# Swin block on eight cores: per-head query tiles filled by SyncE's DMAs instead of masked VectorE copies, scores in 64x64 tiles

## The chip, the cores and the metric

The kernel runs on all 8 cores of one Trainium2 chip, two of the 16 images on each; the cores exchange nothing. The metric is the device time of the slowest core in microseconds (us). TensorE does the matrix products (PE in the profile; PEld is its loading of the stationary operand), VectorE is DVE, ScalarE is ACT, GpSimd is POOL, and SyncE (SP) issues DMAs.

## The reference, cut to what matters

One shifted-window transformer block (192 channels, 6 heads of 32, windows of 7x7 = 49 tokens, hidden size 768) on images of 56x56:

```
xw  = windows(roll(layernorm(x), -3))           # (window, 49, 192)
q, k, v = split(xw @ qkv_w.T + qkv_b)           # 6 heads of 32
s   = (q / sqrt(32)) @ k.T + rpb + mask         # per window and head, 49 x 49
out = softmax(s) @ v @ proj_w.T + proj_b
x   = x + roll(unwindow(out), 3)
x   = x + gelu(layernorm(x) @ fc1_w.T + fc1_b) @ fc2_w.T + fc2_b
```

All is float32. The kernel does most products in float16 with each operand split in a high and a low half, so a product becomes three: high x high, high x low, low x high.

## The kernel before

A core's images are worked in 8 turns (the index s, t, u or m; `PAIRS` = 8). A turn is one row of 8 windows (`NW`) of both images: T = 392 tokens of each. The stages of `STEPS` follow one another for a turn: statistics and normalising in token layout, transposes to channels, queries and keys (`queries_keys`, `queries_keys_45`), values, scores, softmax, transposing the probabilities (`turn_probs`, then `probs_hi` on ACT and `probs_lo` on DVE), attending, projecting, the second normalising, `hidden` (fc1), `activate` and `hidden_lo` (POOL), `contract` (fc2) and `contracted`. Stages of neighbouring turns overlap.

The order of the instructions on each engine is not written out. `plan()` is a greedy list scheduler that runs when the kernel is built: from `STEPS` (engine, number of parts, length in ns, rank), `LENGTHS`, `TRANSFERS`, `ARRIVAL`, `NEEDS` and `AFTER` it takes, again and again, the part that can start soonest (a higher rank makes it wait a little), and gives each PSUM tile one of the 8 banks. Every engine then executes its own list in order; semaphores alone tie the engines together. A stage that stands late in an engine's list therefore waits for all that stands before it.

Queries come out of the matrix product with two heads of 32 channels under one another in each 64 partitions: tiles 0 and 1 hold four heads of one image each, tile 2 the last two heads of both images. ACT writes the high half of the queries, DVE the low half (`q_full[tile]`, 128 x 2 x 392 in float16). Then `spread_queries` on DVE makes `q_heads[tile]`, in which the queries of a window stand twice, 64 columns each (49 and 15 of padding): in the first copy the partitions of odd heads are multiplied by zero, in the second those of even heads. That is a `tensor_scalar` with a column of 0 and 1 from `HEAD_MASK`, two instructions for each of three tiles: 6 in a turn, 48 in all (L1152).

The scores of one window and two heads are then one matmul for each of the three products: the stationary operand is 64 partitions x 128 columns of `q_heads`, the moving one 64 x 49 of the keys, the result 128 x 49, head a in PSUM partitions 0 to 63 and head b in 64 to 127 (L673). A turn has 8 windows x 6 pairs of heads x 3 products = 144 such matmuls. The two of a round, `one` and `two`, lie in different partitions (0 to 63 and 64 to 127 of the array's rows).

SyncE issues all loads at the start and then, for each turn, a store of the result and the load of `xs` for the turn that is three later:

```
            for s in range(PAIRS):
                store(s)
                if s + X_TILES < PAIRS:
                    load_channels(s + X_TILES)
```

These are not in the planner's lists. A load waits for its slot's store to have landed.

Of the kernel before, what the change touches and what calls it, by code (L numbers as in the profile page):

```python
# [17 lines left out]
HD = C // HEADS  # L18
N = WS * WS
NP = 64  # L20
NW = W // WS
# [51 lines left out]
    "queries_keys_45_lo": ("dve", 2, 540, -75054), "spread_queries": ("dve", 3, 670, 31470),  # L73
# [18 lines left out]
    "contract": ("pe", 3 * HT, 500, 100847), "contracted": ("dve", 3, 480, 104785),  # L92
}
# [5 lines left out]
TRANSFERS = {"statistics_1": 3500, "shortcut": 7000}  # L99
# [54 lines left out]
    "shortcut": lambda s, i: [("contracted", 2, s - X_TILES)],  # L154
# [15 lines left out]
    "contracted": lambda s, i: [("contract", HT * i + HT - 1, s), ("add_fc2_bias", i // 2, s)],  # L170
}
# [45 lines left out]
def plan():  # L217
# [10 lines left out]
    order = {engine: [] for engine in ("pe", "act", "dve", "pool")}  # L228
    ends, free = {}, {engine: 0 for engine in order}
    waiting = {}  # L230
    for s in range(PAIRS):
        for step in STEPS:
            for i in range(STEPS[step][1]):
                waiting.setdefault((engine_of(step, i, s), step), []).append((step, i, s))
# [4 lines left out]
    def ready(step, i, s):  # L239
# [6 lines left out]
        for need in needs:  # L246
# [4 lines left out]
            at = max(at, ends[need] + HANDOVER + TRANSFERS.get(step, 0))  # L251
# [49 lines left out]
def swin_block(nc, x_tok, x_win, w_a, w_b, w_fc2, vectors, rpb, mask, ident, out):  # L301
# [3 lines left out]
    with ctx:  # L305
# [36 lines left out]
        q_heads = [sb(f"q_heads{i}", [128, 2, NW, 2, NP], f16) for i in range(3)]  # L342
# [59 lines left out]
        q_spread = sem("q_spread")  # L402
# [101 lines left out]
        def _(sp):  # L504
# [31 lines left out]
            for s in range(PAIRS):  # L536
                store(s)
                if s + X_TILES < PAIRS:
                    load_channels(s + X_TILES)
# [6 lines left out]
        def _(pe):  # L546
# [119 lines left out]
            def window_scores(t, n, w, product):  # L666
# [5 lines left out]
                queries = q_heads[tile][r, q_part, w].rearrange("p a n -> p (a n)")  # L672
                return nc.tensor.matmul(bank("s", n, t)[:, win], queries,  # L673
# [3 lines left out]
            def scores(t, i):  # L677
# [3 lines left out]
                if i % 2 == 0:  # L681
# [10 lines left out]
                    pe.wait_ge(q_spread, 3 * t + (1 if i == 0 else 3))  # L692
                    pe.wait_ge(qk_hi, 4 * t + (3 if i == 0 else 4))
                    pe.wait_ge(qk_lo, 4 * t + (3 if i == 0 else 4))
                for w in range(NPAIR * (i % 2), NPAIR * (i % 2) + NPAIR):
                    for product in range(3):
                        one = window_scores(t, first, w, product)
                        two = window_scores(t, second, w, product)
# [269 lines left out]
        def _(dve):  # L968
# [46 lines left out]
            def clear_pads():  # L1015
# [3 lines left out]
                for pads in q_heads:  # L1019
                    dve.memset(pads[:, :, :, :, N:NP], 0.0)  # L1020
# [123 lines left out]
            def spread_queries(t, tile):  # L1144

                if tile == 2:
                    dve.wait_ge(ql_lo, 2 * t + 1)
                else:
                    dve.wait_ge(qk_lo, 4 * t + tile + 1)
# [275 lines left out]
```

## Time and profile before

| | us |
|---|---|
| median of 3 runs | 468.82 (452.85, 468.82, 478.55) |
| the profiled execution: its own time | 451.72 |
| its span on the slowest core (core 3) | 449.9 |
| spans of the 8 cores | 443.1 to 449.9 |
| PE busy | 383.4 (85% of the span), 4720 matmuls |
| PEld busy | 240.2 (53%) |
| DVE busy | 355.5 (79%), 926 instructions |
| ACT busy | 300.6 (67%) |
| POOL busy | 280.7 (62%) |

All durations below come from the profiled execution. Busy time is the union of an engine's instructions; matmuls overlap one another, so a busy PE is not PE at its peak. The mean granted clock of core 3 is 0.924 of full speed. The 16 DMA engines moved 18.97 MB, 42 GB/s over the span.

### The profile page before, as it was taken

The numbers are of one execution on the slowest core, as the hardware profiler recorded it, in microseconds if no ns is written. First come the engines' busy times: TensorE is split into PE (matmuls) and PEld (weight loads), VectorE is DVE, ScalarE is ACT, GpSimd is POOL, SyncE is SP. The second block draws the span as 40 slices with busy tenths as digits, with TensorE's granted clock in tenths as the row PEclk, the third lists the DMA queues.
The fourth block names the chain that finished last, engine by engine and source line by source line (L and its number), as shares of the span: only waits on it lengthen the run. The fifth ranks groups of instructions, "written<-read, shape, count | busy, mean of one in ns | idle before, by whom it ended". The sixth has DMA issues, their size and how long they took to land.

```text
span 449.9 us, 12721 instructions; the slowest of 8 cores (443.1 to 449.9 us)
## 1 busy us (share of the span) xinstructions
PE 383.4 (85%) x4720; PEld 240.2 (53%) x4720; DVE 355.5 (79%) x926; ACT 300.6 (67%) x639; POOL 280.7 (62%) x349
## 2 busy tenths in 40 slices
PE   4995288396889799897989799898989898899996
PEld 2854246263566456563656446563665556565543
DVE  4499989999989968999589958998499948981701
ACT  0335284588856984597856975688847897489491
POOL 4976920657968585666938575667437298337671
PEclk9597589779989999898999989899989999999999
DMA  7941000100010200120020300011000300001011
GB/s 191 321 141 42 14 4 2 55 1 0 4 54 3 107 4 4 55 84 24 3 56 1 107 3 4 1 61 48 3 4 0 109 1 4 2 11 46 1 54 55
DMA packets 5515, 18.97 MB, mean 42 GB/s; under 512 B 704, under 2 KB 2112, under 8 KB 5456
## 3 DMA queue, kind: packets, MB, share of 16 engines
q1 hardware_dynamic: 4496, 14.15, 9.5%
q10 hardware_dynamic: 960, 4.02, 3.1%
q8 instruction: 39, 0.64, 0.6%
q14 instruction: 20, 0.16, 0.1%
HBM read 13.35 MB, written 4.82 MB: 40 GB/s over the span
## 4 chain that ended last, share of the span: by engine, by line
PE 34%; DVE 32%; ACT 14%; issue 9%; POOL 7%; DMA 2%; ACTq 0%; SPq 0%; DVEq 0%; POOLq 0%
PE ps L787 9%; PE ps L563 9%; DVE turned L1067 6%; PE ps L559 5%; ACT gelu L931 5%; DVE q_heads L1152 4%; ACT h_hi L931 4%; POOL h_lo L1308 2%; DVE row_sum L1193 2%; DVE stats L1034 2%; DMA stage_b<-in_w_b 2%; DVE logits L1174 2%; PE ps L613 2%; ACT turned L853 2%; POOL rstd L1259 2%
## 5 line engine op out<-in xcount | busy, mean ns | idle before, releaser
L1308 POOL TENSOR_TENSOR h_lo<-gelu,h_hi 128x392 f16<-128x392 f32 x96 | 88.9, 934 | 55.2 <-ACT h_hi L931 53.8
L1067 DVE TENSOR_TENSOR turned<-ps,turned 64x294 f16<-64x294 f32 x128 | 59.0, 461 | 24.5 <-ACT turned L853 22.4
L931 ACT ACTIVATE gelu<-ps,bias 128x392 f32<-128x392 f32 x96 | 60.5, 630 | 17.4 <-PE ps L563 17.3
L1259 POOL TENSOR_TENSOR rstd<-var,power_sb 98x4 f32<-98x4 f32 (+1 forms) x24 | 30.1, 1252 | 60.9 <-DVE less L1045 60.7
L931 ACT ACTIVATE h_hi<-ps,bias 128x392 f16<-128x392 f32 x96 | 61.0, 635 | 0.0
L853 ACT CAST turned<-ps 64x294 f16<-64x294 f32 x128 | 51.7, 404 | 11.3 <-PE ps L709 9.6
L1315 POOL TENSOR_TENSOR logits<-logits,row_max 128x392 f32<-128x392 f32 x48 | 40.3, 858 | 25.4 <-DVE row_max L1185 25.3
L787 PE MATMUL ps<-h_hi,w_hi 128*128 128x392 f16 (+1 forms) x192 | 50.4, 346 | 1.1 <-POOL h_lo L1308 0.8
L787 PE MATMUL ps<-h_lo,w_hi 128*128 128x392 f16 (+1 forms) x192 | 49.9, 341 | 0.0
L787 PE MATMUL ps<-h_hi,w_lo 128*128 128x392 f16 (+1 forms) x192 | 49.6, 340 | 0.0
L1324 POOL TENSOR_TENSOR probs<-expd,row_inv 128x392 f32<-128x392 f32 x48 | 39.6, 844 | 14.9 <-DVE row_inv L1198 11.8
L563 PE MATMUL ps<-x2a_hi,wa_hi 128*128 128x392 f16 x96 | 32.7, 341 | 14.5 <-DVE turned L1067 14.0
L1300 POOL TENSOR_TENSOR xs<-xs,vec 128x784 f32<-128x784 f32 (+1 forms) x32 | 38.0, 1198 | 0.9 <-DMA xs<-in_x_win 0.9
L709 PE MATMUL ps<-ident_sb,probs 113*128 113x113 f32 x192 | 26.2, 282 | 13.2 <-POOL probs L1324 12.4
L842 ACT ACTIVATE x_tok<-ps,shift,rstd 98x192 f32<-98x192 f32 x60 | 25.8, 511 | 15.2 <-POOL shift L1262 15.2
L1152 DVE TENSOR_SCALAR q_heads<-q_full,vec 128x784 f16<-128x784 f16 x48 | 35.5, 796 | 0.2
L939 ACT ACTIVATE expd<-logits 128x392 f32<-128x392 f32 x48 | 23.6, 525 | 15.3 <-POOL logits L1315 14.6
L563 PE MATMUL ps<-x,wb_hi 128*128 128x392 f16 x96 | 32.4, 337 | 0.0
L563 PE MATMUL ps<-x2a_lo,wa_hi 128*128 128x392 f16 x96 | 32.4, 337 | 0.0
L563 PE MATMUL ps<-x2a_hi,wa_lo 128*128 128x392 f16 x96 | 32.4, 337 | 0.0
L673 PE MATMUL ps<-k_hi,q_heads 64*128 64x49 f16 x768 | 22.3, 188 | 11.1 <-issue 5.0
L1281 POOL TENSOR_SCALAR xtok<-xtok,rstd,shift 98x192 f32<-98x192 f32 x60 | 31.3, 536 | 0.4
(147 smaller groups left out, 1034.8 us busy)
## 6 DMA issues: line engine op xcount, KB each, us to landing
xs<-in_x_win SPq DMA_DIRECT2D x8, 588.0 KB, 4.0
out_dram<-xs SPq DMA_DIRECT2D x7, 588.0 KB, 2.9
xtok<-in_x_tok ACTq DMA_DIRECT2D x6, 588.0 KB
xtok<-in_x_tok SPq DMA_DIRECT2D x2, 588.0 KB
score_bias<-in_mask SPq DMA_DIRECT2D x3, 392.0 KB, 11.0
out_dram<-xs SPq DMA_DIRECT2D x3, 196.0 KB, 1.9
stage<-in_w_fc SPq DMA_DIRECT2D x1, 576.0 KB, 15.0
stage_a<-in_w_a SPq DMA_DIRECT2D x1, 480.0 KB, 11.2
```

The source lines that it names most:

```text
L563: nc.tensor.matmul(d, w[rows, cols], a[rows], start=start, stop=stop))
L787: last = nc.tensor.matmul(dst[side(par) if part == 2 else slice(0, CA), 0:T], w2[:, cols], hh[par][:, j, :], start=j == 0 and n == 0, stop ...
L853: last = act.copy(pt_hi_sb[par][rows, g, :, b], by_head(bank("pt", i, u)[rows]))
L931: act.activation(tile, bank("f", i, m)[:, 0:T], ACT.Gelu, bias=bias[:, BF1 + j:BF1 + j + 1], scale=1.0 / W_SCALE).then_inc(done, 1)
L1067: last = dve.tensor_tensor(pt_lo_sb[par][rows, g, :, b], by_head(bank("pt", i, u)[rows]), pt_hi_sb[par][rows, g, :, b], ALU.subtract)
L1152: last = dve.tensor_scalar(q_heads[tile][:, :, :, half, 0:N].rearrange("p a w n -> p (a w) n"), q_full[tile][:, :, :].rearrange("p a (w n) ...
L1259: pool.tensor_tensor(rstd[0:TG, cols], var[0:TG, cols], power_sb[0:TG, cols], ALU.pow).then_inc(chain, 1)
L1281: pool.tensor_scalar(part, part, rstd1[0:TG, i:i + 1], shift1[0:TG, i:i + 1], ALU.mult, ALU.add).then_inc(norm1, 1)
L1300: return pool.tensor_tensor(x1, x1, vec[:, col:col + 1].unsqueeze(2).to_broadcast(list(x1.shape)), ALU.add)
L1308: pool.tensor_tensor(h_lo[par][:, j, :], gelu[:, i % HT, :], h_hi[par][:, j, :], ALU.subtract).then_inc(low_done, 1)
L1315: pool.tensor_tensor(rows, rows, row_max[:, n, :].unsqueeze(2) .to_broadcast([128, NW, N]), ALU.subtract).then_inc(s_shifted, 1)
L1324: pool.tensor_tensor(probs[:, par, p].rearrange("p g b n -> p (g b) n")[:, :, 0:N], expd[:, n % PH, :].rearrange("p (w n) -> p w n", n=N), ...
```

## The change

- `spread_queries` leaves DVE. SyncE now issues four DMAs for each tile, one for each head's 32 partitions, from `q_full` into `q_heads`: 12 in a turn, 96 in all, 49 KB each. Head a's rows go to plane a of `q_heads`, and the other rows of a plane keep the zeros with which DVE clears all of `q_heads` once at the start. The 49 columns of a window are no longer padded apart: windows follow one another.
- The semaphore `q_spread` becomes one for each tile and counts 64 for each turn.
- `window_scores` makes one head's scores: 64 partitions x 64 columns stationary (the window's 49 columns and the 15 after them), 64 x 49 moving, result 64 x 49. A turn has 288 such matmuls instead of 144, in rounds of four that lie in the four quarters of the array.
- `plan()` gets SyncE as a fifth engine: the spreading, the stores and the loads are put into its list by planned times (`LANDING` is the time that a transfer is taken to last after its issue), and the lists of all engines are made anew from the changed table.

```diff
--- before.py
+++ after.py
@@ -70,7 +70,7 @@
     "queries_keys_45": ("pe", 2, 930, 92659), "queries_keys_45_hi": ("act", 2, 470, -49025),
-    "queries_keys_45_lo": ("dve", 2, 540, -75054), "spread_queries": ("dve", 3, 670, 31470),
+    "queries_keys_45_lo": ("dve", 2, 540, -75054), "spread_queries": ("sp", 3, 1600, 0),
     "values": ("pe", 2, 1640, 4488), "values_hi": ("act", 4, 380, -54057),
@@ -90,13 +90,16 @@
     "contract": ("pe", 3 * HT, 500, 100847), "contracted": ("dve", 3, 480, 104785),
+    "store": ("sp", 1, 500, 0), "load_channels": ("sp", 1, 500, 0),
 }
...
 
-TRANSFERS = {"statistics_1": 3500, "shortcut": 7000}
+TRANSFERS = {"statistics_1": 3500}
+
+LANDING = {"spread_queries": 2300, "store": 3500, "load_channels": 5000}
 ARRIVAL = {("statistics_1", 0): 4300, ("statistics_1", 1): 9000, ("shortcut", 0): 16000,
@@ -151,7 +154,7 @@
     "project": lambda s, i: [("attended_lo", 1, s), ("shortcut", i, s)],
-    "shortcut": lambda s, i: [("contracted", 2, s - X_TILES)],
+    "shortcut": lambda s, i: [("load_channels", 0, s)] * (s >= X_TILES),
     "projected": lambda s, i: [("project", i // 2, s), ("shortcut", i // 2, s)],
@@ -168,6 +171,8 @@
     "contracted": lambda s, i: [("contract", HT * i + HT - 1, s), ("add_fc2_bias", i // 2, s)],
+    "store": lambda s, i: [("contracted", 2, s)],
+    "load_channels": lambda s, i: [("store", 0, s - X_TILES)],
 }
@@ -225,11 +230,13 @@
 
-    order = {engine: [] for engine in ("pe", "act", "dve", "pool")}
+    order = {engine: [] for engine in ("pe", "act", "dve", "pool", "sp")}
     ends, free = {}, {engine: 0 for engine in order}
...
         for step in STEPS:
+            if step == "load_channels" and s < X_TILES:
+                continue
             for i in range(STEPS[step][1]):
@@ -248,7 +255,7 @@
                 return None
-            at = max(at, ends[need] + HANDOVER + TRANSFERS.get(step, 0))
+            at = max(at, ends[need] + HANDOVER + TRANSFERS.get(step, 0) + LANDING.get(need[0], 0))
         return max(at, ARRIVAL.get((step, s), 0))
@@ -339,7 +346,7 @@
         q_full = [sb(f"q_full{i}", [128, 2, T], f16) for i in range(3)]
-        q_heads = [sb(f"q_heads{i}", [128, 2, NW, 2, NP], f16) for i in range(3)]
+        q_heads = [sb(f"q_heads{i}", [128, 2, 2, T + NP - N + 1], f16) for i in range(3)]
         k_hi, k_lo = ([sb(f"{n}{i}", [128, T], f16) for i in range(3)] for n in ("k_hi", "k_lo"))
@@ -399,7 +406,7 @@
         ql_full, ql_hi, ql_lo = sem("ql_full"), sem("ql_hi"), sem("ql_lo")
-        q_spread = sem("q_spread")
+        q_spread = [sem(f"q_spread{i}") for i in range(3)]
         v_full = sem("v_full")
@@ -533,10 +540,23 @@
                 load_channels(s)
-            for s in range(PAIRS):
-                store(s)
-                if s + X_TILES < PAIRS:
-                    load_channels(s + X_TILES)
+            def spread_queries(t, tile):
+
+                if tile == 2:
+                    sp.wait_ge(ql_lo, 2 * t + 1)
+                else:
+                    sp.wait_ge(qk_lo, 4 * t + tile + 1)
+                sp.wait_ge(pads_clear, 2)
+                wait(sp, s_full, 2 * PH * t)
+                for head in range(128 // HD):
+                    rows = slice(HD * head, HD * head + HD)
+                    sp.dma_start(q_heads[tile][rows, head % 2, :, 0:T], q_full[tile][rows, :, :]
+                                 ).then_inc(q_spread[tile], 16)
+
+            stages = {"spread_queries": spread_queries, "store": lambda s, i: store(s),
+                      "load_channels": lambda s, i: load_channels(s)}
+            for step, i, s in order["sp"]:
+                stages[step](s, i)
 
@@ -663,14 +683,14 @@
 
-            def window_scores(t, n, w, product):
+            def window_scores(t, n, w, product, a):
 
...
                 q_part, k = ((0, k_hi), (0, k_lo), (1, k_hi))[product]
-                queries = q_heads[tile][r, q_part, w].rearrange("p a n -> p (a n)")
-                return nc.tensor.matmul(bank("s", n, t)[:, win], queries,
+                return nc.tensor.matmul(bank("s", n, t)[side(a), win],
+                                        q_heads[tile][r, a, q_part, N * w:N * w + NP],
                                         k[tile][r, win], start=product == 0, stop=product == 2,
@@ -689,13 +709,15 @@
                         pe.wait_ge(ql_lo, 2 * t + 2)
-                    pe.wait_ge(q_spread, 3 * t + (1 if i == 0 else 3))
+                    for tile in (0,) if i == 0 else (1, 2):
+                        pe.wait_ge(q_spread[tile], 64 * (t + 1))
                     pe.wait_ge(qk_hi, 4 * t + (3 if i == 0 else 4))
...
                     for product in range(3):
-                        one = window_scores(t, first, w, product)
-                        two = window_scores(t, second, w, product)
+                        for a in range(2):
+                            one = window_scores(t, first, w, product, a)
+                            two = window_scores(t, second, w, product, a)
                 if i % 2 == 1:
@@ -1016,8 +1038,9 @@
                     dve.memset(pads[:, :, :, N:NP], 0.0)
-                for pads in q_heads:
-                    dve.memset(pads[:, :, :, :, N:NP], 0.0)
+                for queries in q_heads:
+                    last = dve.memset(queries[:, :, :, :].bitcast(f32), 0.0)
+                last.then_inc(pads_clear, 1)
 
@@ -1140,20 +1163,6 @@
                                                 ALU.subtract)
-
-            def spread_queries(t, tile):
-
-                if tile == 2:
-                    dve.wait_ge(ql_lo, 2 * t + 1)
-                else:
-                    dve.wait_ge(qk_lo, 4 * t + tile + 1)
-                wait(dve, s_full, 2 * PH * t)
-                for half in range(2):
-                    last = dve.tensor_scalar(
-                        q_heads[tile][:, :, :, half, 0:N].rearrange("p a w n -> p (a w) n"),
-                        q_full[tile][:, :, :].rearrange("p a (w n) -> p (a w) n", n=N),
-                        vec[:, HEAD_MASK + half:HEAD_MASK + half + 1], None, ALU.mult)
-                last.then_inc(q_spread, 1)
 
@@ -1220,7 +1229,7 @@
                       "normed_lo_1": normed_lo_1, "queries_keys_lo": queries_keys_lo,
-                      "queries_keys_45_lo": queries_keys_45_lo, "spread_queries": spread_queries,
+                      "queries_keys_45_lo": queries_keys_45_lo,
                       "values_lo": values_lo, "biased": biased, "row_maxima": row_maxima,
```

## Rows read from the trace of the kernel before

**Rows 1.** The profile page, the chain that ended last, by engine and by line.
```profile
PE 34%; DVE 32%; ACT 14%; issue 9%; POOL 7%; DMA 2%; ACTq 0%; SPq 0%; DVEq 0%; POOLq 0%
PE ps L787 9%; PE ps L563 9%; DVE turned L1067 6%; PE ps L559 5%; ACT gelu L931 5%; DVE q_heads L1152 4%; ACT h_hi L931 4%; POOL h_lo L1308 2%; DVE row_sum L1193 2%; DVE stats L1034 2%; DMA stage_b<-in_w_b 2%; DVE logits L1174 2%; PE ps L613 2%; ACT turned L853 2%; POOL rstd L1259 2%
```
**Rows 2.** Busy time by stretch, core 3, one turn's length.
```profile
252.60:304.00 51.40, 46.23 (x581) 28.05 (x580) 43.14 (x114) 37.33 (x81) 33.56 (x42) 0.93 0.08 26
```
**Rows 3.** The same for instructions on q_heads: PE, PEld, DVE, clock, DMA share, GB/s.
```profile
252.60:304.00 51.40, 2.65 (x144) 2.21 (x144) 4.96 (x6) 0.93 0.08 26
```
**Rows 4.** The chain that ended last, in order of time: start, length, what.
```profile
304.49 2.98 DVE q_heads L1152 x4
307.47 0.90 issue
308.98 0.37 DVE turned L1067
```
**Rows 5.** Waits of PE from 150 to 356: total us, times, longest.
```profile
PE ps L563 <- DVE turned L1067: 9.8, 4, 2.6
PE ps L673 <- DVE logits L1174: 3.6, 3, 1.2
PE ps L731 <- DVE turned L1067: 2.3, 4, 0.7
```
**Rows 6.** Waits from 40 to 150.
```profile
PE ps L563 <- DVE turned L1067: 3.2, 1, 3.2
```
**Rows 7.** The chain again, its first and its last turn.
```profile
34.90 2.12 DVE q_heads L1152 x2
344.15 3.08 DVE q_heads L1152 x2
```
**Rows 8.** Timeline from 252 to 279, ACT, PE and DVE.
```profile
254.44 1.65 ACT L853 CAST turned<-ps 64x294 f16<-64x294 f32 x4
259.18 0.49 PE L563 MATMUL ps<-x2a_hi,wa_hi 128*128 128x392 f16 x1 [2.59 <-DVE turned L1067]
260.04 1.00 DVE L1152 TENSOR_SCALAR q_heads<-q_full,vec 128x784 f16<-128x784 f16 x2
273.08 1.16 DVE L1141 SCALAR_TENSOR_TENSOR k_lo<-ps,bias,k_hi 128x392 f16<-128x392 f32 x2
278.62 0.20 PE L673 MATMUL ps<-k_hi,q_heads 64*128 64x49 f16 x2
```
**Rows 9.** Timeline of PE inside one part of scores.
```profile
280.35 0.21 PE L673 MATMUL ps<-k_hi,q_heads 64*128 64x49 f16 x4
280.40 0.18 PE L673 MATMUL ps<-k_lo,q_heads 64*128 64x49 f16 x2
280.42 0.21 PE L673 MATMUL ps<-k_hi,q_heads 64*128 64x49 f16 x4
```
**Rows 10.** Timeline of PE inside attend, weights of 32 columns.
```profile
269.01 0.27 PE L731 MATMUL ps<-turned,v_hi 113*32 113x98 f16 x8
269.11 0.22 PE L731 MATMUL ps<-turned,v_lo 113*32 113x98 f16 x4
269.15 0.27 PE L731 MATMUL ps<-turned,v_hi 113*32 113x98 f16 x8
```
**Rows 11.** Weight loads by shape: busy us, mean ns of one.
```profile
L731 PEld LDWEIGHTS ps<-turned,v_hi 113*32 113x32 f16 x768 | 17.0, 95 | 11.0 <-issue 10.6
L787 PEld LDWEIGHTS ps<-h_hi,w_lo 128*64 128x64 f16 x96 | 5.4, 110 | 2.5
```
**Rows 12.** DMA issues: size of each, us to landing.
```profile
xs<-in_x_win SPq DMA_DIRECT2D x8, 588.0 KB, 4.0
out_dram<-xs SPq DMA_DIRECT2D x3, 196.0 KB, 1.9
```
**Rows 13.** Timeline of SyncE's queue.
```profile
251.21 0.33 SPq L509 DMA_DIRECT2D xs<-in_x_win  x1
```
**Rows 14.** All engines from 30 to 34, the DMA share second to last.
```profile
30.00:34.00 4.00, 3.95 (x82) 2.47 (x80) 3.65 (x10) 1.73 (x5) 4.00 (x9) 1.00 0.00 0
```

## The prediction

> **What bounds the kernel now.** I read the page's chain first. It is split almost evenly, 34% PE and 32% DVE, and the masked copies alone hold 4% of it, some 18 us of the 449.9 us span [rows 1]. So no engine is the bound by itself; the two hand work back and forth. Next the stretches. From about turn 3 the kernel repeats every 51.4 us: PE is busy 46.2 us of that and DVE 43.1 [rows 2]. PE is the fuller engine, 90%, and stands idle 5.1 us in a turn. That number caps what any relief of DVE can give in a steady turn. The same view for `q_heads` alone says what the change touches: 4.96 us of DVE, 2.65 us of PE [rows 3].
>
> Then I asked what PE's idle time waits for. From 150 to 356 us, four turns, it is 9.8 us in four waits for `turned` (the low halves of the probabilities), all ahead of fc1's matmuls (L563); 3.6 us for `logits`, and 2.3 us for `turned` ahead of attend [rows 5]. The first kind is what matters. The chain shows how it comes about: four masked copies take 2.98 us in DVE's list, 0.90 us of issue follow, and only then comes `turned` [rows 4]. ACT had cast the data that this `turned` needs from 254.44 on, four casts in 1.65 us, while PE could go on only at 259.18, after 2.59 us of idleness [rows 8]. `probs_lo` is late because it is queued behind the copies, not because its input is late. It frees the PSUM bank that fc1 wants.
>
> **What the change removes.** 48 masked copies; 4.96 us of DVE in a steady turn [rows 3]. What is saved is not that time but the waits behind it. (a) The four waits, 9.8 us [rows 5]. Without copies, `turned` can start when two casts are done, 254.44 + 0.83 = 255.3, and two of them end by 256.3; PE's idle time began at 259.18 - 2.59 = 256.6 [rows 8]. So all of the 2.59 us can go. What is late next is PE itself and then `logits`, 1.2 us [rows 5]. I take 9.8 us, bounds 5 and 9.8. (b) The same wait in the turn before, 3.2 us, once [rows 6]. (c) In the last turn two copies stand 3.08 us on the chain [rows 7]; what follows them on DVE has other inputs too, so I take half, 1.5 us, bounds 0 and 3.1. (d) In the first turn two copies stand 2.12 us on the chain [rows 7]; their place is taken by DMAs, so see below; I take 0. Sum: 9.8 + 3.2 + 1.5 = 14.5 us.
>
> **What it adds on PE.** 144 more matmuls in a turn, and as many weight loads. A round of two 64x128 matmuls takes 25 ns now: the six from 280.35 to 280.42 are three rounds in some 0.07 to 0.08 us [rows 9]. The new round has four matmuls in the four quarters of the array, and there are again 72 rounds in a turn. If the four run beside one another, a round costs what it did and PE gains no work at all. Attend shows that matmuls in different column strips do: 12 of them with 98 moving columns start within 0.14 us, four for each 47 ns [rows 10]. The loads are the open point. A load of 32 columns shows 95 ns and one of 64 columns 110 ns [rows 11], so 15 ns for 32 columns, 0.47 ns a column, and 30 ns for 64. Four loads of 32 columns one after another would be 60 ns, which is more than attend's 47, so loads overlap as well. The price then lies between 25 ns a round (nothing) and 60 ns (two loads of 30 ns one after another in each half of the rows, the halves side by side). I take 30 ns, the length of one load, because rows 10 are the nearest case: +5 ns x 72 x 8 = 2.9 us, and since PE is 90% full I count all of it on the path. Bounds 0 and 35 x 576 = 20 us.
>
> On the weight load the Trainium skill has a rule against this change: TensorEngine Tiling (Array Packing), Restrictions, says that column tiling switches off the fast weight load. The old 128-column tile could use it, the new 64-column tile cannot. No row here shows the load's rate itself; what the two column-tiled shapes give is the 0.47 ns a column above, and by the rule the sum would be the 30 ns case or the 60 ns case above.
>
> **What it adds on SyncE and the DMA rings.** 12 DMAs in a turn. Issuing one takes 0.33 us [rows 13], so a tile's four take 1.3 us and a turn's twelve 4 us of a queue that is otherwise nearly empty. Landing: no row shows a transfer within SBUF; the nearest are 196 KB in 1.9 us and 588 KB in 4.0 us [rows 12]. For 49 KB I take 1.9 us, bounds 1 and 4 (behind a load of `xs` on the same rings). So a tile's queries come 1.3 + 1.9 = 3.2 us after the low half is ready, instead of about 2. What hides it: in a steady turn the last copy ends at 261.0 and the first score starts at 278.6, because the keys' low halves come only at 273 to 274 [rows 8]. The cover is 17 us, and both latencies fit in it several times. SyncE's list also mixes the spreading with store and load: a spread that stands behind the load of `xs` waits until the store has landed, about 3 us, and then shares the rings with 588 KB. That is 3 + 4 us, still under the cover.
>
> Only the first turn has little cover. Its copies follow the queries at 28 us and 35 us, with scores from 31 us; the rings are empty from 30 us on [rows 14]. I take +1 us, bounds 0 and 3. The larger clearing of `q_heads` at the start lies where DVE waits for its first input; 0.
>
> The Trainium skill again speaks against it, in DMA: Bandwidth & Descriptors, Rules for kernel authors: transfers to disjoint partitions share the engines and should be one transfer, and under 64 KB one pays mostly overhead. No run here shows such a transfer yet. By its fixed cost of about 2 us an estimate would be 2.1 us for a 49 KB transfer, which leaves the sum as it is.
>
> **What it moves.** The planner gets a new table, so every engine's list and the bank of every tile may differ. That can't be read from this trace. Its own length for the copies was 3 x 670 ns, against 4.96 us in the trace [rows 3], so it will not know how much room DVE has gained. I give it no sign and 6 us either way. The chain `contracted`, `store`, `load_channels`, `shortcut` is also planned longer than before (500 + 3500 + 500 + 5000 ns against 7000 ns), which puts `shortcut` later on POOL; the projection that needs it comes 20 us later, so 0.
>
> **Sum.** 451.7 (the profiled execution, 449.9 of span and 1.8 around it) - 14.5 + 2.9 + 1.0 = 441.1 us, 2.3% less. This stands beside 451.7; the three timed runs have a median of 468.8 and a lowest of 452.9, so the same saving on an execution like the median's would give 458, which the range takes in.
>
> **Rivals.**
> - (B) The loads do not overlap within a row half. A round is 60 ns, PE gets 20 us more: 451.7 - 14.5 + 20 + 1 = 458 us. For it: the rule above, and that nothing in the trace has 64x64 tiles. Against: attend's 47 ns. From 45 ns a round on (+11.5 us) the saving is gone to within 3 us.
> - (C) The wait changes its name. PE's 2.6 us of waiting goes, but the new lists put another wait there (`logits`, a bank, ACT's casts), PE being full to 90% with no slack in the order: 451.7 + 2.9 - 3 = 452 us, between 446 and 457. For it: PE and DVE hold a third of the chain each [rows 1], and 0.9 + 0.6 us of other waits for DVE stand in each turn [rows 5]. Against: the input of `turned` is ready 3 us early [rows 8].
> - (D) The spread becomes the late operand, and the kernel is slower. Place: SyncE's list, where a spread is queued behind a store that waits for `contracted`, or behind the load after it; scores wait at `q_spread`, and with them the whole softmax. It decides once the planner puts scores less than some 7 us (3 + 4) behind the queries' low half; now it is 17. Price: if scores come 4 us late in each of 7 turns, 451.7 - 14.5 + 2.9 + 28 = 468 us.
> - That the change does not do what it says would show as copies left on DVE; the diff leaves none, so it gets no chance of its own.
>
> **How the numbers follow.** The forecast, 441 us, has 0.50 and by itself 433 to 447: (a) at its lower bound and the first turn at its upper one raise it, no cost on PE and a lucky order lower it. B has 0.15, C 0.22, D 0.13. Two per cent is about what a measurement of this kernel can tell from no change, so faster is under 442.7 and slower over 460.8. Faster: 0.38 of the forecast's 0.50 and 0.02 of C. Slower: all of D, 0.05 of B and 0.02 of C, together with 0.04 for an order that comes out worse by more than the 6 us. The range 431 to 464 holds the forecast's whole spread, B and C, and the mild part of D.
>
> **What would show it.** DVE without L1152, its busy time 35 us less. In a steady turn of about 49 us, PE waits for `turned` ahead of fc1 gone or under 0.5 us. Scores: 288 matmuls in a turn at 6 to 8 ns each inside a part, PE's busy time for `q_heads` under 3.2 us a turn; 15 ns each would be B. No wait of PE for a DMA except in the first turn, and four issues of 0.33 us per tile on SyncE. The prediction is wrong if PE's idle time per turn stays near 5 us under another name (C), or if scores wait for SyncE's DMAs (D).

## The result and the profile after

The change makes the kernel slower. The median is 463.4 us (459.94 to 473.84, nine runs) against 453.0 us (450.06 to 478.55, ten runs), and the ratio is 1.0237, with a 95% interval of 1.02 to 1.0273. The forecast was 441 us, 2.3% faster. Its range, 431 to 464, just holds the time; its sign is wrong. In some executions of every kernel the cores of a die ran at a lower clock and took some per cent longer: medians are over all executions, every ratio and the times of the experiments over the others alone.

The page of the profiled execution after (463.71 us, core 2), lines 1, 3 and 4; the chain line answers to [rows 1]:
```profile
span 461.9 us, 15089 instructions; the slowest of 8 cores (451.5 to 461.9 us)
PE 393.1 (85%) x5872; PEld 249.9 (54%) x5872; DVE 327.5 (71%) x878; ACT 301.0 (65%) x639; POOL 279.0 (60%) x349
q8 instruction: 48, 0.79, 0.7%
PE 41%; DVE 24%; ACT 12%; issue 11%; POOL 5%; DMA 4%; SPq 2%; ACTq 0%; DVEq 0%; POOLq 0%
```
And the same of before, for the two lines that were not shown:
```profile
PE 383.4 (85%) x4720; PEld 240.2 (53%) x4720; DVE 355.5 (79%) x926; ACT 300.6 (67%) x639; POOL 280.7 (62%) x349
q8 instruction: 39, 0.64, 0.6%
```
DVE lost 28 us (355.5 to 327.5) where the prediction had 35: the copies' 35.5 us are gone, and its other work takes some 7 us more. DVE's share of the chain fell from 32% to 24%. PE has 1152 matmuls and 1152 weight loads more, and a queue nobody looks at, the one that carries instructions, moved 48 packets where it had moved 39.

PE's waits over the whole span, by line: what it waited for, us in total, times, longest. They answer to [rows 5] and [rows 6].
```profile
PE ps L692 <- issue: 20.2, 16, 4.3
...
PE ps L753 <- DVE turned L1090: 5.7, 4, 1.6
...
PE ps L692 <- DMA q_heads<-q_full: 4.3, 2, 2.6
PE ps L753 <- issue: 3.9, 7, 1.4
...
PE ps L583 <- DVE turned L1090: 0.8, 3, 0.3
```
The wait that I wanted gone is gone: fc1 (now L583) waits 0.8 us in all for `turned`, where [rows 5, 6] have 13 us; only attend (L753) still waits for it. Another wait is at the head, and it has no releaser: 20.2 us of "issue" inside the scores (L692). Ahead of eleven of these 16 waits, 19.1 us of the 20.2, PE has no semaphore instruction at all.

The same length in the steady part, beside [rows 2], and below it `q_heads` alone, beside [rows 3]:
```profile
203.60:255.00 51.40, 43.94 (x706) 27.62 (x703) 35.23 (x98) 34.52 (x75) 31.39 (x40) 0.93 0.15 47
...
203.60:255.00 51.40, 3.71 (x288) 3.03 (x288) 0.00 (x0) 0.93 0.15 47
```
DVE's copies are 0.00, yet PE stands idle 7.5 us of the 51.4 now, where it stood 5.1. The stretch is no longer a whole turn, either: the first scores of turns 3 to 6 are 51.7, 54.4 and 51.1 us apart, and were 51.4, 51.3 and 49.5 before. The timeline of PE shows where the time goes. Inside one part of scores of turn 4 (turns count from 0), the counterpart of [rows 9], and then two stops with a short wait for DVE between them (start, length, what, count; in brackets the idle time before it):
```profile
226.44 0.20 PE L692 MATMUL ps<-k_lo,q_heads 64*64 64x49 f16 x4
226.47 0.23 PE L692 MATMUL ps<-k_hi,q_heads 64*64 64x49 f16 x8
...
226.73 0.20 PE L692 MATMUL ps<-k_lo,q_heads 64*64 64x49 f16 x4
...
229.26 0.22 PE L692 MATMUL ps<-k_hi,q_heads 64*64 64x49 f16 x5 [0.79 <-issue]
...
230.50 0.22 PE L692 MATMUL ps<-k_hi,q_heads 64*64 64x49 f16 x4 [0.27 <-DVE logits L1183]
...
231.14 0.22 PE L692 MATMUL ps<-k_hi,q_heads 64*64 64x49 f16 x5
235.67 0.26 PE L692 MATMUL ps<-k_hi,q_heads 64*64 64x49 f16 x3 [4.30 <-issue]
```
PE stops in the middle of a product: five of a run of eight matmuls at 231.14, the other three 4.3 us later. That cannot be a buffer or a semaphore of the program. Now count what PE executed between the two stops, by the view of windows (PE matmuls, then PEld weight loads, in brackets):
```profile
229.20:231.36 2.16, 1.83 (x126) 1.55 (x126) 1.59 (x4) 1.07 (x3) 1.67 (x4) 1.00 0.17 26
```
126 + 126, and the trace has 4 semaphore instructions of PE in it: 256. Over the run, PE's queue holds 12,387 instructions (2 x 5872 and 643 others), 48.4 x 256, and 48 packets moved; before it is 10,070, 39.3 x 256, and 39 packets. A packet is 16 KB (0.79 MB in 48), so it brings 256 instructions, a block. PE is out of instructions.

So I counted PE's instructions in every trace, on all eight cores, and looked for each matmul or load that starts over 0.5 us after the start of the instruction ahead of it, where that one is no semaphore instruction. In the 14 traces (before, after and the twelve below) every one is an instruction whose number is 187 modulo 256, and none stands elsewhere. The sum of these times is what I call the gaps: **1.4 us a core before (one gap), 24.2 us after (14 gaps; 21.3 to 26.6 by core)**. Without the time in which the instruction ahead is still at work it is 1.1 and 20.9 us. That is theory F: PE stands still until its next block of instructions has come.

The traces also hold the packets themselves, and they say how a stop comes about. In all 755 stops of the 14 traces PE goes on 0.8 to 1.7 us (median 1.4) after an instruction packet has landed. In after, the packet that PE waits for starts 1.5 us (median; 0.8 to 3.4 for nine in ten) after PE has begun the block before it, and takes 1.0 us. Together that is 3.9 us from the start of one block to the first instruction of the next. So what counts is how long PE works on a block. Over the 14 traces, blocks on which PE worked under 2 us end in a stop in 183 of 214 cases, those under 3 us in 583 of 800, those over 3.5 us in 61 of 3,701.

A stop also costs clock. Busy time of PE and its granted clock in stretches of 5 us (columns as in [rows 2]), after, then before at the same place:
```profile
231.00:236.00 5.00, 0.70 (x58) 0.55 (x44) 2.04 (x4) 4.25 (x9) 1.59 (x2) 0.82 0.39 124
236.00:241.00 5.00, 5.00 (x20) 2.91 (x19) 3.73 (x16) 0.00 (x0) 1.31 (x3) 0.50 0.02 5
```
```profile
236.00:241.00 5.00, 5.00 (x26) 2.68 (x25) 4.23 (x19) 2.61 (x7) 3.21 (x5) 0.81 0.00 0
```
After the 4.3 us stop the clock is at its lower level (0.50) for the whole stretch. It is no single case: over the 38 stops of 2 us or more in after, the mean granted clock is 0.91 in the 5 us ahead of a stop and 0.61 in the 5 us behind it. A core spends 84.5 us at the lower level in after, and 61 us before.

The planner's new lists did a second thing that I had not foreseen. The chain that ended last, around turn 2 (start, length, what):
```profile
116.18 1.17 DVE q_full L1164 x2
...
117.46 0.60 SPq L553
...
124.45 0.60 SPq L553
...
125.09 3.16 DMA q_heads<-q_full
...
128.69 0.57 PE ps L692 x48
```
Twelve DMA issues, all queued on SyncE within 8 us, and the landing stand on the chain. In this turn nothing is left of the 17 us of cover, since the new lists put the scores close behind. On the old lists (e2 below) PE waits for `q_heads` once only, 1.8 us in turn 0.

### The profile page after: what moved, and what is told of

It is laid out like the page before. It is cut to its first block, busy times and chain, and to the rows that moved or that the text cites. A ratio compares the mean times of both kernels' runs of the same rounds, so it can differ in the third digit from the quotient of the medians.

```text
span 461.9 us, 15089 instructions; the slowest of 8 cores (451.5 to 461.9 us)
## 1 busy us (share of the span) xinstructions
PE 393.1 (85%) x5872; PEld 249.9 (54%) x5872; DVE 327.5 (71%) x878; ACT 301.0 (65%) x639; POOL 279.0 (60%) x349
## 4 chain that ended last, share of the span: by engine, by line
PE 41%; DVE 24%; ACT 12%; issue 11%; POOL 5%; DMA 4%; SPq 2%; ACTq 0%; DVEq 0%; POOLq 0%
PE ps L583 10%; PE ps L809 9%; PE ps L579 7%; DVE turned L1090 6%; PE ps L692 4%; ACT gelu L953 4%; ACT h_hi L953 3%; ACT turned L875 3%; POOL h_lo L1317 3%; PE ps L633 2%; DMA stage_b<-in_w_b 2%; PE ps L591 2%; PE ps L731 2%; SPq L553 2%; DVE row_sum L1202 2%
## 5 line engine op out<-in xcount | busy, mean ns | idle before, releaser
L1317 POOL TENSOR_TENSOR h_lo<-gelu,h_hi 128x392 f16<-128x392 f32 x96 | 87.8, 929 | 56.5 <-ACT h_hi L953 55.5
L875 ACT CAST turned<-ps 64x294 f16<-64x294 f32 x128 | 51.7, 404 | 9.7 <-PE ps L731 8.0
L809 PE MATMUL ps<-h_hi,w_lo 128*128 128x392 f16 (+1 forms) x192 | 49.5, 339 | 0.0
L692 PE MATMUL ps<-k_hi,q_heads 64*64 64x49 f16 x1536 | 29.7, 195 | 21.3 <-issue 15.1
L692 PEld LDWEIGHTS ps<-k_hi,q_heads 64*64 64x64 f16 x1536 | 24.9, 115 | 29.7 <-issue 26.7
L731 PE MATMUL ps<-ident_sb,probs 113*128 113x113 f32 x192 | 27.0, 290 | 10.5 <-POOL probs L1333 9.9
L1183 DVE SCALAR_TENSOR_TENSOR logits<-ps,score_bias 128x392 f32<-128x392 f32 x48 | 25.7, 548 | 11.0 <-PE ps L692 10.9
L1057 DVE BATCH_NORM_STATS2 stats<-ps 98x6 f32<-98x192 f32 x64 | 19.1, 352 | 20.0 <-PE ps L623 19.9
L583 PE MATMUL ps<-x2a_hi,wa_hi 128*128 128x392 f16 x96 | 32.1, 334 | 1.3 <-DVE turned L1090 0.8
L583 PE MATMUL ps<-x,wb_hi 128*128 128x392 f16 x96 | 31.7, 330 | 0.0
L583 PE MATMUL ps<-x2a_lo,wa_hi 128*128 128x392 f16 x96 | 31.7, 330 | 0.0
L583 PE MATMUL ps<-x2a_hi,wa_lo 128*128 128x392 f16 x96 | 31.6, 330 | 0.0
```

The source lines that it names most:

```text
L583: nc.tensor.matmul(d, w[rows, cols], a[rows], start=start, stop=stop))
L692: return nc.tensor.matmul(bank("s", n, t)[side(a), win], q_heads[tile][r, a, q_part, N * w:N * w + NP], k[tile][r, win], start=product == ...
L731: last = nc.tensor.transpose(bank("pt", i, u)[:, 128 * p:128 * p + PROBS], probs[0:PROBS, par, p, g], ident_sb[0:PROBS, 0:PROBS])
L809: last = nc.tensor.matmul(dst[side(par) if part == 2 else slice(0, CA), 0:T], w2[:, cols], hh[par][:, j, :], start=j == 0 and n == 0, stop ...
L875: last = act.copy(pt_hi_sb[par][rows, g, :, b], by_head(bank("pt", i, u)[rows]))
L1317: pool.tensor_tensor(h_lo[par][:, j, :], gelu[:, i % HT, :], h_hi[par][:, j, :], ALU.subtract).then_inc(low_done, 1)
```

## Experiments

All on eight cores. "Gaps" is the sum defined above, the mean over the cores; "short blocks" are blocks of 256 instructions on which PE works under 3 us, by core. Each ratio is to runs of before made beside it.

| run | what | gaps, us (number) | short blocks | times, us | ratio to before |
|---|---|---|---|---|---|
| before | | 1.4 (1) | 2.0 | median 453.0 | 1 |
| after | | 24.2 (14) | 14.1 | median 463.4 | 1.024 [1.020, 1.027] |
| e1 | 64x64 tiles alone | 23.1 (13) | 17.5 | 476.3, 480.1 | 1.058 [1.037, 1.079] |
| e2 | DMAs alone, old lists | 1.5 (1) | 2.0 | 441.6, 444.6 | 0.980 [0.961, 0.999] |
| e3 | both, old lists | 22.2 (13) | 13.0 | 461.0, 464.1 | 1.023 [1.004, 1.043] |
| e4 | DMAs alone, new lists | 3.3 (3) | 2.0 | 441.0 to 442.2 | 0.978 [0.968, 0.987] |
| e5 | after, 128 instructions later | 7.0 (6) | 5.8 | 440.9, 441.5 | 0.977 [0.964, 0.990] |
| e6 | after, two products | 1.8 (2) | 2.0 | 443.1 | |
| e7 | e4, each score matmul twice | 13.9 (9) | 9.6 | 461.0 | |
| e8 | e4, planner told | 3.5 (3) | 0.9 | 443.0 to 446.7 | 0.986 [0.973, 0.999] |
| e9 | after, 256 later | 24.3 (14) | 13.9 | 462.9, 463.2 | 1.023 [1.014, 1.032] |
| e10 | before, 128 later | 3.8 (4) | 3.6 | 449.2 to 452.8 | 0.998 [0.994, 1.001] |
| e11 | after, 64 later | 14.6 (11) | 13.6 | 444.2, 445.6 | 0.983 [0.974, 0.991] |
| e12 | e4, 128 later | 1.2 (1) | 0.0 | 443.7 to 446.3 | 0.982 [0.976, 0.988] |

**e1, the tiles alone** (masked copies and all lists as before):
```diff
-                return nc.tensor.matmul(bank("s", n, t)[:, win], queries,
+                return nc.tensor.matmul(bank("s", n, t)[side(a), win], q_heads[tile][r, q_part, w, a],
```


> The kernel before, its lists on every engine and its masked copies unchanged; only the scores are made head by head in 64x64 tiles (288 matmuls a turn). Theory F (instruction supply): the trace of the changed kernel has PE gaps with no semaphore behind them, 0.7 to 4.5 us each, always 256 PE instructions (or a multiple) apart, each just after a 16 KB instruction packet of PE; more PE instructions in a short time cause them. So here too: gaps of this kind of 10 to 20 us in sum, and 460 to 470 us. Rival P (the new lists are the cause): only the longer rounds count, 32.5 against 25.9 ns, 6.6 ns x 576 = 3.8 us, so at most 457 us, and no such gaps.

Measured: 476 to 480 us, more than any theory gave. Nothing but the shape and number of matmuls differs from before, so the loss belongs to the tiles, not to DMAs or planner. PE's waits:
```profile
PE ps L672 <- issue: 20.4, 12, 4.8
PE ps L563 <- DVE turned L1067: 10.2, 6, 3.2
```
and, of before:
```profile
PE ps L673 <- issue: 5.0, 1, 5.0
PE ps L731 <- issue: 1.1, 1, 1.1
```
The 5.0 us of before is not a stop of this kind: it stands behind a semaphore instruction, at 235 modulo 256, and comes back here as 4.8 us of the first line. The other 15.6 us of that line are new. The second line is the old one of [rows 5, 6]. The time is 23 to 27 us over the median of before. The gaps grew by 21.7 us and the longer rounds are 3.8 us; a core also spends 87.5 us at the lower clock, where it was 61. How much of each lies on the path was not split.

**e2, the DMAs alone** (64x128 matmuls, `q_heads` laid out as before, lists and banks as before, the spread taken from DVE's list into SyncE's):
```diff
+                    sp.dma_start(
+                        q_heads[tile][rows, :, :, head % 2, 0:N].rearrange("p a w n -> p (a w) n"),
+                        q_full[tile][rows, :, :].rearrange("p a (w n) -> p (a w) n", n=N)
+                    ).then_inc(q_spread[tile], 16)
...
+        order["dve"] = [part for part in order["dve"] if part[0] != "spread_queries"]
+        order["sp"] = sorted(times, key=times.get)
```


> The other half alone: SyncE's DMAs fill q_heads (in the layout of before, so runs of 98 bytes), scores in 64x128 tiles, and PE, ACT and POOL keep the lists of before, DVE too but without the copies; SyncE's list is sorted by the old planned times. Theory F: this is the part with the gain that I forecast, PE's waits for the turned tiles ahead of fc1 go: 438 to 446 us. Rival P: the same, since the lists are the old ones. Rival D (the spread becomes the late operand): scores wait for DMAs, 450 us or more.

Measured: 441.6 and 444.6, with these two waits of PE:
```profile
PE ps L697 <- DMA q_heads<-q_full: 1.8, 1, 1.8
...
PE ps L588 <- DVE turned L1094: 0.7, 1, 0.7
```
The relief of DVE is worth some 2% (the interval is 0.1 to 3.9%), which is about what the forecast gave to it.

**e3, the whole change on the lists of before** (after, planned with the table of before; SyncE's list from its times):
```diff
-        order, BANK, BEFORE, *_ = plan()
+        order, BANK, BEFORE, _, ends = plan()
...
+                times["spread_queries", i, s] = ends["spread_queries", i, s]
+            times["store", 0, s] = ends["contracted", 2, s] + HANDOVER
```


> The whole change, but with the lists and banks of before on PE, ACT, POOL and DVE (less the copies). Theory F: the gain of the DMA part less the instruction gaps, 10 to 20 us above the kernel with the DMA part alone: 450 to 460 us. Rival P: the new lists cost what is lost, so here 442 to 448 us.

Measured: 461.0 and 464.1, as after, and over the 450 to 460 that I had put down for F. The replanning is not the cause.

**e4, after with 64x128 matmuls** (after's own lists; `q_heads` laid out as before, so that one matmul can take both heads, and the DMAs write it in runs of 98 bytes):
```diff
-                return nc.tensor.matmul(bank("s", n, t)[side(a), win],
-                                        q_heads[tile][r, a, q_part, N * w:N * w + NP],
+                return nc.tensor.matmul(bank("s", n, t)[:, win],
+                                        q_heads[tile][r, q_part, w].rearrange("p a n -> p (a n)"),
```


> The changed kernel with its own new lists, but scores in 64x128 tiles again (144 matmuls a turn, layout of q_heads as before). Theory F: the gaps go, some 20 us of them off the path or not, 442 to 450 us. Rival P: the lists are what costs, so 457 to 462 us.

Measured: 441.0 to 442.2, 2.2% faster than before (1.3 to 3.2%). Core 5, PE's waits and about one steady turn:
```profile
PE ps L694 <- DMA q_heads<-q_full: 6.2, 3, 4.4
PE ps L754 <- DVE turned L1091: 5.4, 4, 1.4
...
PE ps L585 <- DVE turned L1091: 0.8, 3, 0.3
```
```profile
203.00:251.00 48.00, 45.01 (x588) 28.20 (x586) 38.20 (x108) 37.59 (x81) 33.06 (x42) 0.96 0.22 53
```
In these 48.0 us PE is idle 3.0 us. "Issue" has left the head of the list. e1 to e4 are a square: the tiles cost 23 to 27 us without the DMAs and about 20 with them, and the DMAs without the tiles give 8 to 12 us.

**e5, the instructions shifted.** The square says "tiles", which could still be the array (rival B) or the instructions. So I changed neither the tiles nor their number: after, with 64 one-column matmuls (64 loads and 64 matmuls, 128 instructions) at the very start, while PE still waits for its first inputs.
```diff
             warm_up(WARM_UPS[0])
+            for _ in range(64):
+                nc.tensor.matmul(ps[:, BANKS - 1, 0:1], turned[0][:, 0:128], turned[0][:, 0:1],
+                                 start=True, stop=True)
```


> The changed kernel with 64 more matmuls of one column (128 more PE instructions) at the very start, where PE waits for the first weights; all work behind them is the same. Theory F (PE's instructions come in blocks of 256, and PE stands still when it has used up what is loaded): the gaps stay 256 PE instructions apart counted from the program's start, so they cut the work 128 instructions earlier than before, also in the middle of other parts of scores; their number and sum stay within a third, 16 to 33 us a core. Rival Q (the gaps come from the scores' work itself, as a PSUM or array effect): they stay at the same matmuls of the scores, so at another count modulo 256.

Measured: 440.9 and 441.5, 22 us less than after, for more work. The array does the same matmuls as in after, so B is out. The stops are at 187 modulo 256 still, as F has it, but the other half of F's forecast missed: I expected 16 to 33 us of gaps, merely moved, and they fell to 7.0 us. On core 4 the one short stop near 227, and then the stretches that had the 4.3 us stop and the low clock in after:
```profile
227.12 0.25 PE L692 MATMUL ps<-k_hi,q_heads 64*64 64x49 f16 x7 [0.43 <-issue]
```
```profile
231.00:236.00 5.00, 4.91 (x37) 3.19 (x35) 4.97 (x19) 2.33 (x6) 4.31 (x6) 1.00 0.00 2
236.00:241.00 5.00, 5.00 (x54) 3.42 (x53) 4.91 (x13) 4.87 (x13) 5.00 (x7) 1.00 0.01 3
```

**e6, two products instead of three** (the product of the queries' low half and the keys' high half is left out: 192 matmuls a turn in 64x64 tiles):
```diff
-                    for product in range(3):
+                    for product in range(2):
```


> The changed kernel, and each score is summed from two of its three products (query low half x key high half is left out): 192 matmuls a turn instead of 288, 64x64 tiles as they are. Theory F: about 384 instructions in scores instead of 576 (with 64x128 tiles 288), so the gaps lie between: 8 to 14 us in sum against 25, time 448 to 455 us. Rival Q: gaps go with the number of matmuls, a third less, 17 us, and 457 us.

Measured: gaps 1.8 us, 443.1 us. Both are below what I expected of F. The dose does not go in proportion: with 384 instructions a turn in scores instead of 576 a core has 2.0 short blocks, as before, and nearly every packet comes in time. There is one time only, and PE has a third fewer score matmuls, so the time by itself says little.

**e7, the wide tiles with the instructions of the narrow ones** (e4, every score matmul issued twice, so the second and third product go into the sums twice):
```diff
+                        for _ in range(2):
                             one = window_scores(t, first, w, product)
                             two = window_scores(t, second, w, product)
```


> The kernel with DMAs and new lists and 64x128 tiles (the one that took 442.1 us), every scores matmul issued twice: as many PE instructions as in the changed kernel, and no 64x64 tile. Theory F: the gaps come back 256 instructions apart, 12 to 22 us a core (a round of 26 ns holds four instructions, not eight, so each block lasts 0.6 us longer); 460 to 472 us with 15 us more of rounds. Rival Q (the 64x64 tiles are the cause): no gaps beyond the 3 to 5 us that were there, 450 to 458 us.

Measured: gaps 13.9 us, 461.0 us.
```profile
PE ps L694 <- issue: 12.0, 8, 2.5
q8 instruction: 48, 0.79, 0.7%
```
The shape of the tile does not matter; with 64x128 tiles and 5872 matmuls the stops are back. The array's own share of the 19 us is 1152 more matmuls at the 12.5 ns of [rows 9], 14 us at the most if nothing overlapped, so the time of this run does not prove F; that all its stops are at 187 modulo 256 speaks for it.

**e8, the planner told the measured lengths of the spread:**
```diff
-    "queries_keys_45_lo": ("dve", 2, 540, -75054), "spread_queries": ("sp", 3, 1600, 0),
+    "queries_keys_45_lo": ("dve", 2, 540, -75054), "spread_queries": ("sp", 3, 2500, 0),
-LANDING = {"spread_queries": 2300, "store": 3500, "load_channels": 5000}
+LANDING = {"spread_queries": 3500, "store": 3500, "load_channels": 5000}
```


> The same kernel with DMAs, new lists and 64x128 tiles, the planner told what was measured for the spreading: 2500 ns for a tile's four issues (they take 0.6 us each) and 3500 ns to the landing, instead of 1600 and 2300. If the waits of scores for DMAs in turns 1 and 2 (6.2 us on core 5) cost time, they go and it takes 436 to 441 us; if the order matters little, 440 to 445 us.

Measured: 443.0 to 446.7, no better than e4, and outside what I expected if the waits had cost time (436 to 441). On the slowest core the wait did shrink, from 6.2 us to
```profile
PE ps L694 <- DMA q_heads<-q_full: 1.5, 1, 1.5
```
and the kernel gained nothing by it.

**e9, a shift by a whole packet.** e5 has a rival: the added matmuls may help by themselves (an earlier clock, another start). If so, twice as many should help as well. If the packets are the cause, 256 instructions change nothing.
```diff
-            for _ in range(64):
+            for _ in range(128):
```


> The changed kernel with 128 one-column matmuls (256 PE instructions, one whole block) at the start, in the 5 us that PE waits there. Theory F: block boundaries cut the work where they did in the changed kernel, so the gaps return: 15 to 27 us a core and 457 to 464 us. Rival W (the 64 extra matmuls of the earlier run helped by something else, as a warmer start or a later clock): as fast as that run or faster, 438 to 446 us.

Measured: 462.9 and 463.2, gaps 24.3 us in 14. It is as after again.
```profile
PE ps L692 <- issue: 19.5, 17, 3.3
q8 instruction: 49, 0.80, 0.7%
```

**e10 and e12, the shift of e5 on before and on e4**, where there is next to nothing to gain. Same edit.


> The kernel before with the 64 one-column matmuls (128 PE instructions) at the start. Theory F: it has only one gap of this kind (1.3 us), so nothing to win: 448 to 456 us. Rival W: it gains as the changed kernel did, 430 to 440 us.

> The kernel with DMAs, new lists and 64x128 tiles, with 64 one-column matmuls at the start. It has 3 to 5 us of gaps. Theory F: whether they go or others come isn't known beforehand, few of either: 438 to 446 us, the best candidate for a version that beats both kernels.

Measured: 449.2 to 452.8 against 453.0 (interval 0.994 to 1.001), and 443.7 to 446.3 against e4's 441.0 to 442.2. The shift is no gain in itself, and e12 is not the best version that I had hoped for.

**e11, a shift by 64 instructions** (32 matmuls).


> The changed kernel with 32 one-column matmuls (64 PE instructions, a quarter block) at the start. Theory F: the boundaries fall between those of the changed kernel and of the one shifted by 128, so between 441 and 463 us, and the time goes with the sum of the gaps. Rival W: half the gain of 64 matmuls, about 452 us, whatever the gaps.

Measured: gaps 14.6 us, 444.2 and 445.6 us. The gaps lie between those of after and of e5, the time does not: it is 4 us over e5's with 7.6 us more of gaps, and 18 us under after's with 9.6 us less. My expectation that the time goes with the sum missed. What e11 has fewer of are the long stops: 4.1 of 1.5 us or more on a core, against 7.0 in after (2.1 in e5, 0.1 before), and it spends 65 us at the lower clock, against 84.5 (55 in e5).

What ties e5, e9 and e11 together is the place of the block ends. After which of a turn's 288 score matmuls a block ends, on core 0 of each, in brackets the gap there in us where it is over 0.1:

| | after | e9 (+256) | e5 (+128) | e11 (+64) |
|---|---|---|---|---|
| turn 3 | 40, 151 (0.7), 273 (1.9) | 40, 151 (0.7), 273 (2.2) | 92, 209 (0.9) | 8, 122, 241 (0.7) |
| turn 4 | 43, 155 (0.7), 277 (3.5) | 43, 155 (0.8), 277 (5.0) | 96, 213 (0.9) | 12, 128, 245 (0.9) |
| turn 5 | 48, 159 (0.4), 281 (2.6) | 48, 159 (0.5), 281 (2.6) | 100, 217 (0.9) | 16, 130, 249 (0.6) |

64 matmuls added at the start move the last end by 64, 32 by 32, and 128 by none. In after three ends fall in a turn's scores, and PE works 3.0 to 3.2 us and then 1.9 to 2.3 us on the two blocks between them. In e5 there are two ends, and the one block between them lasts 2.9 to 3.2 us. In e11 the block that ends at 128 lasts 2.6 us and no stop follows: a short block makes a stop likely, not sure. In before and e4, one or two ends fall there in these turns, and no block that ends there lasts under 5 us.

## Why the prediction was wrong, by its own steps

**What bounds the kernel, and what the change removes: right in the main.** Waits (a) and (b) went as worked out, and what was left of them is 0.8 us. (c) was not measured by itself. e4 has the large tiles, so it stands beside the sum without a cost of the tiles, 451.7 - 14.5 + 1.0 = 438.2, and took 441.0 to 442.2, 3 to 4 us more. Its steady turns gained more than the 2.6 us that I gave them: the first scores of turns 3 to 6 are 51.4, 51.3 and 49.5 us apart before and 47.7, 47.7 and 47.1 in e4. The start took that back: its first scores come at 37.4 us (31.1 before) and those of turn 2 at 127.1 (126.6), no earlier than before.

**What it adds on SyncE: half right.** Landing was 2.0 us, where I took 1.9. An issue is 0.60 us, not 0.33: the row I took it from was a transfer of another shape, from DRAM, so a tile comes 2.4 + 2.0 = 4.4 us late. In the steady turns the cover held. In turns 1 and 2 the new lists took it away, and PE waits 4.3 us there for `q_heads` (2.6 and 1.7). I had priced the first turn alone, +1 us. That is rival D's mechanism at a sixth of its 28 us. It does not look dear: in e8 most of the wait went and the time did not. The fixed cost of about 2 us that the Trainium skill gives a transfer (DMA: Bandwidth & Descriptors, Anatomy of one DMA, fitted there to transfers issued by GpSimd) agrees with the measured 2.0 us for 49 KB, and in the steady turns it was hidden.

**What it adds on PE: the step that failed.** I counted 144 matmuls and 144 loads more a turn, and priced them as array time only. The array part was nearly right: `k_lo` starts at 226.44 and at 226.73, nine rounds later, so a round is 32.5 ns (four times 8.1) where I took 30; rival B's 60 is out, and PE's busy time for `q_heads` is 3.7 us a turn where I said under 3.2. This is +4 us at the most, with no sign of a load that shuts out its neighbour. What I left out is that each is also an instruction to be brought, and so put that cost at nothing without a reason. In a round a matmul and its load take 8.1 ns together, 4.1 ns an instruction, so in dense scores PE is through a block of 256 in 1.04 us; with the other matmuls between them it takes 1.9 us in turn 4. The next block needs 3.9 us to come (1.5 until its packet starts, 1.0 to move, 1.4 until PE goes on). The packet ahead of the restart at 235.67 starts at 233.15 and lands at 234.2. Before, a pair took 12.5 ns and a turn's scores were 288 instructions, with one or two block ends among them; now they are 576, with two or three.

That missing term is +22 us: after against e5, where lists, tiles and array work are the same. (The tiles as a whole cost 20 to 21 us with the DMAs: e3 against e2, after against e4.) With it the sum is 463, where 463.4 was measured. That 441.1 is e5's time so closely is luck: e5 still has 7.0 us of gaps and the waits for `q_heads`, which its shorter steady turns make up for.

The rivals: B (458) named the right place with the wrong mechanism. C (452) was not it, and D (468) was so to a small part only. That the numbers of B and D both lie within 6 us of 463.4 is an accident. "Whatever is not array time costs nothing" was the unstated assumption in all four.

There was a row to start from: the page of before has the instruction queue with 39 packets for 10,070 instructions. I passed it over. The price could not be read from before, whose one gap is 1.1 us in the last turn (the L731 line under e1). On this the Trainium skill would have spoken the other way: Runtime: NRT & Kernel Launch, Instruction fetch mechanics, says that instructions are refilled in blocks of 256, as the packets here show, but that crossing a block is "mostly hidden", since an engine issues more slowly than blocks arrive. By that rule the term would be nothing and the sum would stay 441. The trace disagrees for PE: 4.1 ns an instruction, and 24.2 us of gaps. It agrees in before, where blocks last longer and the gaps are 1.4 us.

**Still open.** Why a packet starts now 0.8 and now 3.4 us after the end of a block. Other transfers may hold it up: in after, where the DMA engines were busy to 0.2 or more in the 3 us behind a block end (44 of the blocks that last under 6 us), the gap at the next block end was 2.0 us on average, elsewhere (136 blocks) 1.0 us; the 4.3 us stop falls in a stretch with a share of 0.39. The spreading cannot be the cause by itself, since e1 has the same stops without it. How much of the 22 us is the standing still and how much the lower clock behind it was not separated, nor which stops lie on the path.

## What to carry to other kernels

Smaller matmul tiles cost instructions as well as array time: count matmuls and loads, and where PE runs through 256 of them in less than some 3 us (here 583 of 800 such blocks ended in a stop), look in the trace for "issue" in the middle of a product and count 256 from one stop to the next. A kernel at such an edge can win or lose 5% by an unrelated edit at its start, so shift it by half a packet before a change is credited or blamed. The sturdy remedy was to take the DMAs and keep the wide tiles (e2 and e4, 441.0 to 444.6 us); e5 is as fast, but hangs on where its block ends fall.

## What the runs showed of the hardware that was not expected

- PE's instructions come in packets of 16 KB with 256 each; all stops over 0.5 us without a semaphore, on 8 cores in 14 traces, lie at the same number modulo 256, and 128 more instructions at the start are worth 22 us (463.4 to 441), 256 of them nothing (463).
- PE goes on 1.4 us (median of 755 stops) after a packet has landed. Blocks that PE works through in under 3 us end in a stop in 583 of 800 cases, those over 3.5 us in 61 of 3,701.
- Four 64x64 matmuls in the quarters of the array, 64 columns loaded and 49 moving each, take 32.5 ns a round, where one load alone comes to 30 ns by [rows 11]: the loads overlap.
- A stop of 4.3 us is followed by 5 us at the lower clock level (0.50), in which fc2's matmuls take 0.53 us each; the mean clock of the slowest core fell from 0.924 before to 0.909, and a core's time at the lower level rose from 61 to 84.5 us.
- Issuing a transfer within SBUF took SyncE 0.60 us at 49 KB in rows of 784 bytes, where one of 588 KB from DRAM took 0.33; it lands in 2.0 us.
